# Cross attentions: stacking keys straight from their buffer, in twelve transfers

### What is the reference?

```python
Q = split_heads(Query @ W_q.T)
K = split_heads(Key @ W_k.T)
V = split_heads(Value @ W_v.T)
scores = jnp.einsum('bhqd,bhkd->bhqk', Q, K) / jnp.sqrt(jnp.asarray(D_K, dtype=Q.dtype))
scores = jnp.where(mask == 0, jnp.asarray(NEG, dtype=scores.dtype), scores)
attn = jax.nn.softmax(scores, axis=-1)
X = jnp.einsum('bhqk,bhkd->bhqd', attn, V)
X = X.transpose(0, 2, 1, 3).reshape(X.shape[0], -1, HEADS * D_K)
return X @ W_o.T
...
x = _layernorm(x + _L0_xattn_ref(x, ctx_1024, ctx_1024, mask_1x1xSxS2_if1, L0_xattn_W_q, L0_xattn_W_k, L0_xattn_W_v, L0_xattn_W_o), axis=-1)
...
x = _layernorm(x + _L1_xattn_ref(x, ctx_1024, mask_BxS2_bf1, L1_xattn_W_q, L1_xattn_b_q, L1_xattn_W_kv, L1_xattn_b_kv, L1_xattn_W_o, L1_xattn_b_o), axis=-1)
```

### Which lines change?

The key buffers in DRAM and the store to them are gone. Each of the three parts of the stack is filled by four transfers from the on-chip buffer `ks`, one for each 32 of its partitions; each moves 32 partitions of two rows of 375 elements. They are issued behind the six query transfers of the same batch. ScalarE writes new keys to `ks` when all twelve transfers of the last keys have landed, where it waited for the store to land.

```diff
--- before.py
+++ after.py
@@ -450,7 +450,6 @@
         cx = [s.sb(f"cx_{part}", [P, DC, KEYS], F32R) for part in ("high", "low")]
         ks = s.sb("ks", [P, 2 * DC, S2], F32R)
         qs = s.sb("qs", [P, 2 * DC, T], F32R)
-        k_dram = [s.dram(f"k_dram{b}", [2 * D, S2]) for b in range(2)]
         q_dram = [s.dram(f"q_dram{b}", [2 * D, T]) for b in range(2)]
         kk = [s.sb(f"k{b}", [3 * PAIR, H // 2, KEYS], F32R) for b in range(2)]
         q = [s.sb(f"q{b}", [3 * PAIR, H // 2, 2, T], F32R) for b in range(2)]
@@ -480,7 +479,7 @@
         const_ready, mask_ready, v_zero = (s.sem(n) for n in ("const_ready", "mask_ready", "v_zero"))
         mask_loaded = [s.sem(f"mask_loaded{i}") for i in range(2)]
         f_done, f_act, f_dve, stack_zero = (s.sem(n) for n in ("f_done", "f_act", "f_dve", "stack_zero"))
-        q_stored, k_stored = s.sem("q_stored"), s.sem("k_stored")
+        q_stored = s.sem("q_stored")
         q_stacked, k_stacked = s.sem("q_stacked"), s.sem("k_stacked")
         x_stored = s.sem("x_stored")
         s_done, s_max, exped, t_done = (s.sem(n) for n in ("s_done", "s_max", "exped", "t_done"))
@@ -503,7 +502,7 @@
         QUAD = 4
         QUADS = H // QUAD
         VALUES_AT, VALUES_OF_LAST = {8: 0, 12: 1}, {0: 2, 4: 3}
-        Q_PARTS, K_PARTS = 6, 3
+        Q_PARTS, K_PARTS = 6, 12
         block = s.block()
 
         w_copied = [n for n in (KW, VW, QW, OW) if n in split or transposed[n]]
@@ -576,10 +575,6 @@
                 wait_apart(sp, sp_passed, (q_stacked, (b - 1) * Q_PARTS * 16))
                 sp.dma_start(q_dram[parity][:].rearrange("(c p) t -> p c t", p=P), qs[:].bitcast(F32))\
                     .then_inc(q_stored, 16)
-                wait_apart(sp, sp_passed, (f_dve, dve_count(b - 1, K1)))
-                wait_apart(sp, sp_passed, (k_stacked, (b - 1) * K_PARTS * 16))
-                sp.dma_start(k_dram[parity][:].rearrange("(c p) s -> p c s", p=P), ks[:].bitcast(F32))\
-                    .then_inc(k_stored, 16)
 
             def stack(b, parity):
 
@@ -593,11 +588,13 @@
                         sp.dma_start(q[parity][r:r + HD, :, i, :].bitcast(F32),
                                      q_dram[parity][source:source + D, :]
                                      .rearrange("(j i d) t -> i d j t", i=2, d=HD)[i]).then_inc(q_stacked, 16)
-                wait_apart(sp, sp_passed, (k_stored, (b + 1) * 16))
-                for part, source in enumerate((0, D, 0)):
-                    sp.dma_start(kk[parity][part * PAIR:(part + 1) * PAIR, :, 0:S2].bitcast(F32),
-                                 k_dram[parity][source:source + D, :].rearrange("(j r) s -> r j s", r=PAIR))\
-                        .then_inc(k_stacked, 16)
+                wait_apart(sp, sp_passed, (f_dve, dve_count(b - 1, K1)))
+                for part, source in enumerate((0, DC, 0)):
+                    for j in range(P // PAIR):
+                        sp.dma_start(kk[parity][part * PAIR:(part + 1) * PAIR, :, 0:S2]
+                                     .rearrange("r (c j) s -> r c j s", c=DC)[:, :, j, :].bitcast(F32),
+                                     ks[j * PAIR:(j + 1) * PAIR, source:source + DC, :].bitcast(F32))\
+                            .then_inc(k_stacked, 16)
 
             if not mask_by_batch:
                 sp.dma_start(mask_raw[0][:], mask).then_inc(mask_loaded[0], 16)
@@ -835,7 +832,7 @@
                                                     bias=qk_bias[:, 0, m:m + 1])
                     last.then_inc(f_act, 1)
                 else:
-                    wait(act, k_stored, (g + 1) * 16)
+                    wait(act, k_stacked, (g + 1) * K_PARTS * 16)
                     nc.scalar.activation(ks[:, u - K0, :], bank[:, 0:S2], ACT.Identity,
                                          bias=qk_bias[:, 1, u - K0:u - K0 + 1]).then_inc(f_act, 1)
 
```

### What does the profiler show before the change?

The page is one execution under the profiler, slowest core; times in us unless marked ns, Lnnn a source line. Parts: engine busy times, 40 slices in busy tenths (PEclk is TensorE's granted clock), DMA queues, the critical chain, the costliest instruction groups (busy, mean ns, idle before and its releaser), DMA issues. The chain is left out here.

```text
span 2369.7 us, 47860 instructions
## 1 busy us (share of the span) xinstructions
PE 2143.0 (90%) x15571; PEld 1826.6 (77%) x15571; DVE 1680.1 (71%) x4165; ACT 1263.8 (53%) x2628; POOL 536.3 (23%) x451
## 2 busy tenths in 40 slices
PE   7789999877999996998699999789999999999996
PEld 5578788756999975665588788678888888888885
DVE  2468787774888855666477777676777777777666
ACT  3256667653666644666367666544444444444441
POOL 3200000042111053333100000013333333333333
PEclk9799999998999997999799999899999999999998
DMA  4066666322766621000466666144544445444443
GB/s 119 4 151 134 126 131 138 90 68 94 219 206 212 199 82 44 1 0 0 109 142 132 130 135 143 49 104 87 124 103 110 106 101 122 106 105 85 103 88 83
DMA packets 235946, 253.84 MB, mean 107 GB/s; under 512 B 61057, under 2 KB 227282, under 8 KB 235794
## 3 DMA queue, kind: packets, MB, share of 16 engines
q1 hardware_dynamic: 232242, 242.73, 42.7%
q0 software_dynamic: 3552, 9.18, 1.3%
HBM read 202.95 MB, written 41.55 MB: 103 GB/s over the span
## 5 line engine op out<-in xcount | busy, mean ns | idle before, releaser
L846 ACT ACTIVATE cross_pr<-cross_sc,cross_mn 112x375 f32<-112x375 f32 x512 | 307.4, 607 | 222.0 <-DVE cross_mn L942 220.9
L2470 POOL TENSOR_TENSOR switch_gl<-switch_gb,switch_gh 128x896 fp32r<-128x896 f32 (+1 forms) x128 | 267.9, 2093 | 554.9 <-ACT switch_gh L2655 554.9
L942 DVE CUSTOM_DVE_ANT_0 cross_sc<-cross_ps,cross_masked 112x375 f32<-112x375 f32 x512 | 271.5, 543 | 82.4 <-PE cross_ps L731 80.3
L739 PE MATMUL cross_ps<-all_ident,cross_pr 112*125 112x112 f32 x1536 | 255.7, 275 | 43.0 <-DVE cross_pt L949 42.0
L739 PEld LDWEIGHTS cross_ps<-all_ident,cross_pr 112*125 112x125 f32 x1536 | 232.5, 189 | 68.2 <-DVE cross_pt L949 39.0
L2712 DVE SCALAR_TENSOR_TENSOR switch_vt<-switch_ps,switch_chosen,switch_vt 128x128 f32<-128x128 f32 x448 | 126.1, 344 | 204.7 <-PE switch_ps L107 199.5
L731 PE MATMUL cross_ps<-cross_k,cross_q 96*112 96x376 f32 x512 | 212.8, 416 | 13.3 <-DMA cross_k<-cross_k_dram 11.6
L105 PE MATMUL switch_ps<-switch_gh,switch_ow 128*128 128x448 f32 x512 | 194.3, 379 | 23.4 <-POOL switch_gl L2470 17.3
L106 PE MATMUL switch_ps<-switch_gl,switch_ow 128*128 128x448 f32 x512 | 189.6, 370 | 0.0
L107 PE MATMUL switch_ps<-switch_gh,switch_ow 128*128 128x448 f32 x512 | 189.1, 369 | 0.0
L105 PE MATMUL switch_ps<-switch_vw,switchgates_xh 128*128 128x512 f32 x448 | 184.9, 413 | 2.4 <-ACT switch_vt L2634 2.4
(11 more groups left out here) (402 smaller groups left out, 5567.5 us busy)
## 6 DMA issues: line engine op xcount, KB each, us to landing
switch_gb<-switch_gt_rows SPq DMA_DIRECT2D x128, 448.0 KB, 5.0
experts_w_raw<-in_L_ffn_w_dram SPq DMA_DIRECT2D x42, 1024.0 KB, 5.5
cross_k<-cross_k_dram SPq DMA_DIRECT2D x96, 375.0 KB, 8.2
cross_k_dram<-cross_ks SPq DMA_DIRECT2D x32, 750.0 KB, 4.7
all_place<-in_ctx_dram SPq DMA_DIRECT2D x32, 375.0 KB
cross_q<-cross_q_dram SPq DMA_DIRECT2D x192, 56.0 KB, 4.5
all_place<-in_L_ffn_v_w_dram SPq DMA_DIRECT2D x16, 512.0 KB, 6.4
all_place<-in_L_ffn_o_w_dram SPq DMA_DIRECT2D x8, 1024.0 KB, 7.9
```

The costliest lines, as they stand in the source:

```text
L739: last = nc.tensor.transpose(ps[0:KP, TURNED + h % 2, t * T:(t + 1) * T], pr[:, h % NB, t * KP:(t + 1) * KP], ident[0:T, 0:T])
L846: nc.scalar.activation(pr[:, h % NB, :], sc[:, h % NB, :], ACT.Exp, bias=mn[parity][:, h:h + 1], scale=-1.0).then_inc(exped, 1)
L942: nc.vector.tensor_tensor_reduce(out=sc[:, h % NB, :], in0=ps[0:T, SCORES + h % 2, 0:S2], in1=mask_of[:], scale=-0.25, scalar=3e38, op0=AL ...
L2470: pool.tensor_tensor(gl[u % 2][:, experts, :], gb[u % RING][:, experts, :], gh[u % 2][:, experts, :].bitcast(F32), ALU.subtract).then_inc( ...
```

### What were the times without the change?

| | |
|---|---|
| median of 3 runs | 2374.27 us (2369.43 to 2374.74) |
| the profiled execution's own time | 2371.37 us |
| its span | 2369.7 us |
| TensorE matmul busy | 2143.0 us, 90% |
| VectorE busy | 1680.1 us, 71% |
| ScalarE busy | 1263.8 us, 53% |
| packets of the hardware queue, share of 16 DMA engines | 42.7% |
| stores of keys to DRAM | 32, 750.0 KB each, 4.7 us to landing |
| loads of keys to the stack | 96, 375.0 KB each, 8.2 us to landing |

### What did the forecast say?

The prediction took TensorE's stream of scores, turns and value products to bound the kernel. The copy's time going into issuing, 2 to 4 us for the refill and no steady stall summed to +3 us: 2377 us, range 2366 to 2405.

### Did it help?

New time over old: 1.002, so close to no change.

| | before | after |
|---|---|---|
| median of 20 runs each | 2370.86 us (2368.37 to 2374.74) | 2376.0 us (2370.24 to 2382.26) |
| ratio, 95% interval | | 1.002 (1.0014 to 1.0027) |
| the profiled execution's span | 2369.7 us | 2376.9 us |

The kernel is slower by 0.2%, about 5 us of 2371. The loss is not the same in every execution: the changed kernel's twenty times spread over 12.0 us (before: 6.4), and three of them (2370.24, 2370.27 and 2371.70 us) lie at the level of the kernel before. The trace shown here is of an execution on the longer side, 2378.67 us.

The account below looks back on a forecast made before the run.

Parts of the forecast that it names:

- a change within 0.3%: Whole kernel: time stays within 0.3% of the kernel before, chance 0.50, against faster 0.12 and slower 0.38.
- the refill: Head of each cross attention: ScalarE writes the second batch's keys before the first maximum, 1 to 2 us a stage.
- TensorE waits for stacked keys only at the head of each cross attention: Whole kernel: the DRAM copy's wait is exposed only at the two heads, 11.6 us in all; elsewhere stacking runs ahead.
- What the copy through DRAM cost at the head goes into issuing twelve transfers instead of three: Heads: eighteen issues at 0.47 us end at 136.3, landing takes 3.9, keys arrive at 140.2; first score before at 140.14.
- No stall in the steady batches: Steady batches: issues end at 191.4, keys land at 195.3 to 199.6, shorter end expected; ScalarE refills at 198.96.
- The prediction's strongest rival: Steady batches: twelve small transfers hold the queue, refill stalls about 2 us in each of 28, partly reaching TensorE: 2405 us; slower 0.38.

### Why was the prediction right, and what its sum left out?

The prediction was 2377 us (2366 to 2405), with a change within 0.3% as the likeliest outcome; the kernel measured 2376.0 against 2370.86, a ratio of 1.002 (1.0014 to 1.0027). That the total came within 1 us is luck: the forecast stood on the 2374.27 us of three runs of the kernel before, 3.4 us more than its median of twenty, and added 3 us where the change cost 5.1.

- **The main cause.** In the first batch of each cross attention ScalarE stalls for 1.08 and 1.40 us. It wants to write the third batch's keys into the one key buffer, which is held until all twelve transfers of the second stack have landed, and these come late: they queue on SyncE behind the first stack's twelve issues and behind a query store that takes 6.4 us to land when the load of a context is issued ahead of it. TensorE stands still for 1.21 and 1.51 us right behind, and in the first stage its clock falls to 0.50 after that. With that context's load moved behind the query store, and nothing else changed, the store lands in 2.6 us, the stalls are gone and the kernel takes 2370.59 us against 2370.63 for the kernel before (0.9999, 0.9990 to 1.0008). With a second key buffer, and the stack just as late, it takes 2369.72 (0.9998, 0.9989 to 1.0007). So it takes both, the single buffer and the late stack.
- **The step that was missed.** The prediction looked for a stall of ScalarE only in the steady batches and put none in its sum; at the first batch it did not look. Its +3 us was made of 2 to 4 us for the refill, ScalarE's writes of the second batch's keys that now come between the first stack's landing and VectorE's first maximum over scores. That term was sized too high: up to the first maximum the two stages together lost 0.6 us. From there to the last write of keys they grew by 4.7 us, and by only 0.6 with the context's load moved. So about 4 us hang on the late second stack: the stall and, in the first stage, the lower clock. The forecast of a small loss came true with most of it in another place.
- **TensorE waits for stacked keys only at the head of each cross attention: right.** It waits twice, 9.2 us where it was 11.6. In the first batches the landing reaches it by way of ScalarE's stall.
- **What the copy through DRAM cost at the head goes into issuing twelve transfers instead of three: right, by two errors that cancel.** The prediction took 0.47 us an issue and 3.9 us to land. Measured were 0.70 us (8.37 us for twelve) and a median of 2.2 us. The first score came 0.25 and 0.94 us earlier, counted from each stage's mask load, where it forecast no change.
- **The refill ahead of the first maximum: the mechanism is right, the size 0.9 and 0.8 us in the two stages.** The maximum follows the first score by 1.6 us in both, where it was 0.7 and 0.8. With the earlier score the net is 0.67 us more in the first and 0.11 us less in the second, where 1 to 2 us a stage were forecast. With the context's load moved this refill was still there, and no loss could be measured.
- **No stall in the steady batches: right.** In a batch of the first stage the twelve issues end at 195.36 us, 4 us later than forecast, the keys are there near 197 by the median landing, and ScalarE wants the buffer at 203.68. The writes of keys come every 21.89 us in the first stage, as before (181.79 to 203.68; before 177.07 to 198.96).
- **The way to a slower kernel.** The prediction's strongest rival, a refill of the key buffer that stalls in each of 28 batches, did not come about, with transfers that land in a median of 2.2 us. The kernel before, made to wait for the landed stack with its path through DRAM kept, took 2408.04 us (1.0163, 1.0144 to 1.0182), with 15 stalls in the steady batches; that path's loads took a median of 7.9 us to land.

Why is there no gain from 25 MB less in the queue? The copy was on the path at the heads alone, and there the issuing of one stack went from 1.42 to 8.37 us. The kernel with two key buffers, which has the twelve transfers without the stalls, shows no measurable difference.

### What carries over to other kernels?

When a copy in between goes away, the buffer in front of it is held until the last reader behind it is done: look up every writer of that buffer, and above all the first rounds, where the pipeline has no distance yet. In those rounds go through the issuing queue line by line, as what stands ahead of a late transfer there can matter more than the transfer: here one load, which could be issued later at no measurable cost, stood between a loss of 5 us and none. And a buffer comes free with the slowest of its transfers, not with the median one: a wait for loads with a median landing of 8.2 us looked free by 1 us, the slowest of that batch took 13.0, and made to wait for them this kernel lost 37 us.

### What did the runs show of the hardware?

- An issue of an on-chip transfer of keys took 600 ns in the median and 585 at least, although it moves only 93.8 KB; the issues of the loads from DRAM of 375 KB, in the kernel before, took 451 and 303. The runs do not show why. The Trainium skill, "DMA: Bandwidth & Descriptors", section "Rules for kernel authors", advises to coalesce many small transfers into one large one; this trace agrees on the side of issuing, with 8.37 us for twelve against 1.42 for three.
- With the copy gone, other transfers land sooner too: the query stores, whose form did not change, in a median of 2.3 us instead of 5.0, with the DMA engines' share from 180 to 450 us at 0.39 instead of 0.64. The same page of the Trainium skill, section "Anatomy of one DMA — SWDGE (gpsimd) path", puts the fixed cost of a transfer at about 2.0 us, most of it the receipt of the write, and calls DRAM the heaviest target. The trace agrees with about 2 us, though these transfers are issued by SyncE, but hardly shows a heavier target: the shortest landing was 2.1 us for 93.8 KB on the chip and 2.3 us for a query store of 224 KB into DRAM.
- One idle spell of TensorE of 1.21 us in a busy stretch, up to 160.86 us, was followed by a granted clock of 0.50 from 163 to 165 us (mean from 160 to 165: 0.74), the lower of its two levels, and one of 1.51 us in the other stage by none at the lower level (1.00 from 1185 to 1195). What tells the two apart stays open.
